# Reordering the head preparation in the last turn of a layer stack, with borrowed cleared buffers, and four rotary sums on another engine

**Profiler page.** One profiled execution on the slowest core, in us unless ns is written; L12 is line 12 of the kernel. 1 busy time (PEld: TensorE's weight loads), 2 busy tenths in 40 slices (PEclk: granted clock), 3 DMA queues, 4 the chain that ended last, 5 costly groups with the idle time before them and its releaser, 6 DMA issues. The chain is left out here.

```text
span 770.8 us, 20210 instructions; the slowest of 8 cores (766.0 to 770.8 us)
## 1 busy us (share of the span) xinstructions
PE 627.3 (81%) x7800; PEld 398.1 (52%) x7800; DVE 596.5 (77%) x1262; ACT 441.9 (57%) x855; POOL 461.4 (60%) x552
## 2 busy tenths in 40 slices
PE   9205559999999999999899999976567878795994
PEld 7105326565656565665556565644333445563563
DVE  3999379899898989898899889877487666652445
ACT  2020257687787868787777768773456555562320
POOL 3930598888888897989798888840345051500000
PEclk9756799999999999999999999998577989998898
DMA  4800001010500151043105100010060000000000
GB/s 107 255 21 0 0 1 50 2 51 26 163 26 27 36 153 51 2 106 83 51 20 155 40 27 26 26 28 23 9 165 10 1 0 2 2 2 1 1 0 15
DMA packets 33682, 34.02 MB, mean 44 GB/s; under 512 B 6577, under 2 KB 26034, under 8 KB 33586
## 3 DMA queue, kind: packets, MB, share of 16 engines
q1 hardware_dynamic: 32864, 32.37, 15.5%
q10 hardware_dynamic: 722, 0.35, 0.3%
HBM read 21.44 MB, written 0.26 MB: 28 GB/s over the span
## 5 line engine op out<-in xcount | busy, mean ns | idle before, releaser
L913 POOL TENSOR_TENSOR stack_rn<-stack_ss,all_neg_half 128x8 f32<-128x8 f32 x96 | 166.4, 1738 | 15.9 <-DVE stack_ss L1155 15.9
L919 POOL TENSOR_TENSOR stack_t<-stack_qc,turned_sinq 128x256 f32<-128x256 f32 x192 | 140.6, 758 | 30.9 <-ACT stack_qc L964 29.9
L1030 PE MATMUL stack_q_ps<-early_wqk,stack_XT 128*128 128x512 f32 x192 | 104.8, 632 | 7.8 <-DVE stack_qk L1174 7.2
L977 ACT COPY early_QK<-stack_tr_ps 128x512 f32<-128x512 f32 x96 | 56.9, 593 | 52.2 <-PE stack_tr_ps L1042 48.7
L1042 PEld LDWEIGHTS stack_tr_ps<-all_first_ident,stack_qk 128*128 128x128 f32 x384 | 45.9, 143 | 54.8 <-issue 29.6
L1042 PE MATMUL stack_tr_ps<-all_first_ident,stack_qk 128*128 128x128 f32 x384 | 61.3, 283 | 13.0 <-DVE stack_qk L1174 12.1
L1155 DVE TENSOR_REDUCE stack_ss<-stack_sq 128x8 f32<-128x512 f32 x96 | 65.0, 677 | 8.2 <-ACT stack_sq L960 7.5
L960 ACT ACTIVATE stack_sq<-stack_q_ps 128x512 f32<-128x512 f32 x96 | 58.6, 610 | 5.8 <-PE stack_q_ps L1030 5.8
L964 ACT COPY stack_qc<-stack_q_ps 128x512 f32<-128x512 f32 x96 | 56.0, 598 | 9.6 <-PE stack_q_ps L1030 9.0
L924 POOL TENSOR_TENSOR stack_t<-stack_t 128x512 f32<-128x512 f32 x48 | 61.1, 1273 | 0.0
L990 ACT COPY early_PT<-stack_s_ps 64x512 f32<-64x512 f32 x96 | 55.7, 581 | 7.0 <-PE stack_s_ps L1068 5.9
(11 more groups left out here) (328 smaller groups left out, 1531.3 us busy)
## 6 DMA issues: line engine op xcount, KB each, us to landing
stack_V<-stack_V SPq DMA_DIRECT2D x24, 384.0 KB, 3.4
early_wqk<-in_wqkv SPq DMA_DIRECT2D x12, 512.0 KB, 6.6
early_wv<-in_wqkv SPq DMA_DIRECT2D x6, 512.0 KB, 8.0
early_wo<-in_wo SPq DMA_DIRECT2D x6, 512.0 KB, 10.4
early_w<-in_w SPq DMA_DIRECT2D x6, 341.0 KB, 8.6
stack_V<-stack_V SPq DMA_DIRECT2D x24, 64.0 KB, 3.2
early_w<-in_w SPq DMA_DIRECT2D x6, 192.0 KB, 7.2
late_moe_w_g<-in_moe_w_g SPq DMA_DIRECT2D x1, 1024.0 KB, 13.0
```

The costliest lines, as they stand in the source:

```text
L913: pool.tensor_tensor(rn[:, n, :], ss[:, n, :], neg_half[:, 0:8], ALU.pow).then_inc(rn_made.sem, 1)
L919: last = pool.tensor_tensor(o, x, s, ALU.mult)
L977: copy(QK[:, :, 2 * g:2 * g + 2, W + t * P:W + (t + 1) * P], tr_ps[:].rearrange("p (z c) x -> p z c x", z=2)) \
L1030: mm(bank(i, step, n)[:], hT(n % 2), wqk[:, p, n // 2].rearrange("p c n -> p (c n)"), start=True, stop=True) \
```

**Starting point.**

| what | value |
|---|---|
| time, median of 3 (lowest to highest) | 772.88 us (772.81 to 772.98) |
| time of the profiled execution | 772.69 us |
| span of its slowest core, core 4 (the trace shown here) | 770.8 us |
| busy, share of span: PE, DVE, ACT, POOL | 81%, 77%, 57%, 60% |
| mean granted PE clock, cores 0 to 7 | 0.907 to 0.916 |
| 507 to 512 us: DVE busy | 4.46 of 5.00 us |
| 512 to 520 us: PE, DVE busy | 5.79, 4.64 of 8.00 us |
| 520 to 530 us: PE, DVE busy; PE clock | 6.23, 6.71 of 10.00 us; 0.66 |
| 530 to 540 us: PE, DVE busy; PE clock | 6.72, 7.99 of 10.00 us; 0.97 |
| 540 to 555 us: PE, DVE busy; PE clock | 8.36, 8.27 of 15.00 us; 0.61 |
| 555 to 570 us: PE, DVE busy; PE clock | 8.29, 9.51 of 15.00 us; 0.50 |

**Computes.**

```python
x = L0_attn_y_de                                    # 16 x 256 x 128
x = layernorm(x + L0_attn(x))                       # head mixing with entmax
x = layernorm(x + L0_ffn(x))                        # the layer stack, 6 layers:
    for i in range(6):
        x = attn_layer(shift_tokens(x), ...) + x    # local attention, window 32, 16 heads of 64
        x = ffn_layer(shift_tokens(x), ...) + x     # layer norm, gelu
x = layernorm(x + L1_attn(x))                       # the head stage, 16 heads of 8:
    q = rotary((ln(x) @ q_w + q_b)); k = rotary(...) # rotary radius from x
    qn, kn = ln(q), ln(k)
    a = softmax(qn @ kn.T / sqrt(8)) @ v
x = layernorm(x + L1_ffn(x))                        # rms norm, causal attention, 8 experts
```

**Modification.** In the last turn most "heads" steps get later planned times, the square root, the last products and the splits the latest. The clearing of `head_k` and `V_pad` goes from the head stage into POOL's queue of the last stack turn, into buffers that this turn no longer needs (the odd half of `wqk`, the q half of `QK`); the small rows move there from the first stage. In turn 0 of the stack the four rotary sums of POOL are made by DVE. In the head stage POOL's split of group 2 of the first turn gets an earlier place.

```diff
+        self.head_k = weights["wqk"][:, 1].rearrange("p q c n -> p (q c n)").bitcast(BF16).rearrange("p (h t) -> p h t", h=H)
+        self.V_pad = zeroed.QK[:, 0].rearrange("p a c -> p (a c)")[:, 0:2 * HALVES * H * HP] \
+            .rearrange("p (i t h d) -> p i t h d", i=2, t=HALVES, h=H)
...
+    def keys(self, eng):
+        for g in range(4):
+            eng.memset(self.head_k[:, 4 * g:4 * g + 4, :].bitcast(F32), 0.0).then_inc(self.keys_cleared, 1)
+
+    def values(self, eng):
+        for lo, hi, value in ((0, self.D, 0.0), (self.D, self.D + 1, 1.0), (self.D + 1, self.HP, 0.0)):
+            eng.memset(self.V_pad[:, :, :, :, lo:hi], value).then_inc(self.values_cleared, 1)
...
-        AFTER = {"whole": (0,), "wflip": (0.8,), "result": (1.2,), "x": (1.7,), "x1": (4.4,), "xh": (7.1,), "xT": (7.6,), "xTkeep": (7.7,),
-                 "rad": (8,), "qkv": (9, 10.7), "rope": (12.3, 13.3, 14.3, 15.6, 17), "root": (18.5,), "last": (19.5,), "split": (20.5, 20.6)}
+        AFTER = {"rows": (-5,), "keys": (-4,), "values": (9,),
+                 "whole": (-1.36,), "wflip": (0.85,), "result": (1.15,), "x": (1.35,), "x1": (6.85,), "xh": (7.15,), "xT": (10.35,), "xTkeep": (11.15,),
+                 "rad": (6.95,), "qkv": (11.35, 16.85), "rope": (12, 17.85, 19.95, 20.15, 24.45), "root": (26.05,), "last": (26.55,), "split": (28.75, 28.85)}
...
-                elif step == "add" and n in POOL_ADDS:
+                elif step == "add" and n in POOL_ADDS and i:
                     pool.wait_ge(*t1_made(i, n + 1))
...
+                elif step == "heads keys":
+                    pool.wait_ge(*proj_made(i, CHUNKS))
+                    heads_zeroed.keys(pool)
+                elif step == "heads values":
+                    pool.wait_ge(*s_made(i, SPLITS))
+                    heads_zeroed.values(pool)
...
+                elif step == "add" and n in POOL_ADDS and i == 0:
+                    dve.wait_ge(*t1_made(i, n + 1))
+                    dve.wait_ge(*t2_made(i, n + 1))
+                    tt(slot(n), slot(n), t2[:, n % 2, :], ALU.add).then_inc(pool_added.sem, 1)
...
+        FIRST = {("split", 2): 0.5}
...
-            for g in range(G):
-                pool.memset(head_k[:, 4 * g:4 * g + 4, :].bitcast(F32), 0.0).then_inc(keys_cleared, 1)
...
-            nc.scalar.activation(V_pad[:].rearrange("p i t h d -> p (i t h) d"), bc(ident[:, 0:HP], 1, 2 * HALVES * H), ACT.Copy, scale=0.0) \
-                .then_inc(values_cleared, 1)
-            act.wait_ge(values_cleared, 1)
-            nc.scalar.activation(V_pad[:, :, :, :, D].rearrange("p i t h -> p (i t h)"), ident[:, 0:2 * HALVES * H], ACT.Copy, bias=1.0, scale=0.0) \
-                .then_inc(values_cleared, 1)
```

More of the change, by code:

```diff
@@ L139, in layer_norm, with head_mixer @@
     dve.wait_ge(*rstd_made(turn, 1))
-def head_mixer(nc, a, X, neg_half, first, zeroed, rotary, heads_zeroed, fetch_later):
+def head_mixer(nc, a, X, neg_half, first, zeroed, rotary, fetch_later):
     H, D = 16, 8
@@ L217, in _ @@
             rotary.make(pool)
-            heads_zeroed.make(pool)
             pool.wait_ge(half_made, 1)
@@ L630, with __init__ @@
 class HeadsZeroed:
-    def __init__(self, m, k):
+    H, D, HP = 16, 8, 32
+    def __init__(self, m, k, weights, zeroed):
+        H, HP = self.H, self.HP
         self.k = k
@@ L637, in __init__, with rows @@
         self.chosen = m.sb("chosen", [4, P], BF16)
-        self.rows_made = m.sem("rows_made")
-    def make(self, eng):
+        self.head_k = weights["wqk"][:, 1].rearrange("p q c n -> p (q c n)").bitcast(BF16).rearrange("p (h t) -> p h t", h=H)
+        self.V_pad = zeroed.QK[:, 0].rearrange("p a c -> p (a c)")[:, 0:2 * HALVES * H * HP] \
+            .rearrange("p (i t h d) -> p i t h d", i=2, t=HALVES, h=H)
+        self.rows_made, self.keys_cleared, self.values_cleared = (m.sem(n) for n in ("rows_made", "keys_cleared", "values_cleared"))
+    def rows(self, eng):
         chosen = self.chosen
@@ L722, in fetch_ffn, with layer_stack @@
         queue.dma_start(self["b1"][:, p].rearrange("p c k -> p (c k)"), a["b1"][l]).then_inc(landed, 16)
-def layer_stack(nc, X, X0, neg_half, ident, identb, k, weights, rotary, zeroed, prep, a):
+def layer_stack(nc, X, X0, neg_half, ident, identb, k, weights, rotary, zeroed, heads_zeroed, prep, a):
     H, D, W = 16, 64, 32
@@ L841, in layer_stack @@
         DONE = PERIOD * (TURNS - 1) + AT["keep"][-1] + 0.5
-        AFTER = {"whole": (0,), "wflip": (0.8,), "result": (1.2,), "x": (1.7,), "x1": (4.4,), "xh": (7.1,), "xT": (7.6,), "xTkeep": (7.7,),
-                 "rad": (8,), "qkv": (9, 10.7), "rope": (12.3, 13.3, 14.3, 15.6, 17), "root": (18.5,), "last": (19.5,), "split": (20.5, 20.6)}
+        CLEARING = ("heads rows", "heads keys", "heads values")
+        AFTER = {"rows": (-5,), "keys": (-4,), "values": (9,),
+                 "whole": (-1.36,), "wflip": (0.85,), "result": (1.15,), "x": (1.35,), "x1": (6.85,), "xh": (7.15,), "xT": (10.35,), "xTkeep": (11.15,),
+                 "rad": (6.95,), "qkv": (11.35, 16.85), "rope": (12, 17.85, 19.95, 20.15, 24.45), "root": (26.05,), "last": (26.55,), "split": (28.75, 28.85)}
         ORDER += [(DONE + at, TURNS - 1, "heads " + step, n) for step, row in AFTER.items() for n, at in enumerate(row)]
         ORDER = [s[1:] for s in sorted(ORDER)]
+        assert ORDER.index((0, "add", POOL_ADDS[-1])) < ORDER.index((1, "cos", POOL_ADDS[0]))
         USES = [use for use in ORDER if use[1] in ("proj", "v")]
@@ L934, in _ @@
                     prep.split(nc.gpsimd, 0, n)
-                elif step.startswith("heads ") and step != "heads split":
-                    prep.pool(pool, 0, step[6:])
+                elif step == "heads rows":
+                    heads_zeroed.rows(pool)
+                elif step == "heads keys":
[4 more added lines that the diff above has]
+                    heads_zeroed.values(pool)
+                elif step == "heads x":
+                    prep.pool(pool, 0, "x")
         @block.scalar
@@ L1217, in _ @@
                     tt(XT[:, b, :], XT[:, b, :], y_ps[:, 0:1 + T], ALU.add).then_inc(x_done.sem, 1)
-                elif step == "heads split" and n < prep.DVE_SPLITS:
-                    prep.split(nc.vector, 0, n)
+                elif step == "heads split":
+                    if n < prep.DVE_SPLITS:
+                        prep.split(nc.vector, 0, n)
                 elif step == "heads result":
@@ L1222, in _ @@
                     nc.vector.tensor_copy(X0[:, 0:HALVES, :], tr_ps[:, 0:HALVES, :]).then_inc(out_read.sem, 1)
-                elif step.startswith("heads ") and step != "heads split":
+                elif step.startswith("heads ") and step not in CLEARING:
                     if step == "heads x":
@@ L1294, in head_attention @@
         parts = prep.parts
-        V_pad = m.sb("V_pad", [2, HALVES, H, HP])
+        V_pad, head_k = zeroed.V_pad, zeroed.head_k
         pair_q = m.sb("pair_q", [PAIRS, T], BF16)
-        head_k = m.sb("head_k", [H, T], BF16)
         top = m.sb("top", [G, HALVES, 4])
@@ L1319, in head_attention @@
         TAIL_STEPS = {False: 8, True: 3}
-        keys_cleared, values_cleared, rows_made = m.sem("keys_cleared"), m.sem("values_cleared"), zeroed.rows_made
+        keys_cleared, values_cleared, rows_made = zeroed.keys_cleared, zeroed.values_cleared, zeroed.rows_made
         DVE_SPLITS, dve_split, pool_split = prep.DVE_SPLITS, prep.dve_split, prep.pool_split
@@ L1354, in head_attention @@
             steps["y"] = (24.8,)
-        ORDER = sorted((at + H * i, i, step, n) for i in range(TURNS) for step, row in AT[i >= B].items() for n, at in enumerate(row))
+        FIRST = {("split", 2): 0.5}
+        ORDER = sorted((at + H * i if i else FIRST.get((step, n), at), i, step, n)
+                       for i in range(TURNS) for step, row in AT[i >= B].items() for n, at in enumerate(row))
         ORDER = [(i, step, n, i >= B) for _, i, step, n in ORDER if i or (step not in PREPARATION and (step != "split" or n >= prep.EARLY_SPLITS))]
@@ L1546, in _ @@
                     if i == 0:
-                        dve.wait_ge(values_cleared, 2)
+                        dve.wait_ge(values_cleared, 3)
                     nc.vector.tensor_copy(V_pad[:, i % 2, :, 0:KV[causal], 0:D], heads(prep.qkv[:, :, qk_n * D:QKV[causal]], KV[causal])) \
@@ L1812, in build @@
             zeroed = Zeroed(early)
-            heads_zeroed = HeadsZeroed(early, stack)
+            heads_zeroed = HeadsZeroed(early, stack, weights, zeroed)
             prep = HeadPrep(nc, early, X, X0, neg_half, ident, {False: rotary})
@@ L1828, in build @@
                 rotations = RotaryTables(turned, a, stack)
-                head_mixer(nc, a, X, neg_half, first, zeroed, rotations, heads_zeroed, fetch_stack)
-                layer_stack(nc, X, X0, neg_half, ident, identb, stack, weights, rotations, zeroed, prep, a)
+                head_mixer(nc, a, X, neg_half, first, zeroed, rotations, fetch_stack)
```

(1 more changed line is left out.)

**Predicted.** DVE and PE were taken to set the pace in the last stack turn. Gains of 0.2 (stack end), 0.7 (head stage) and 0.5 us (POOL's sums) made 1.4 us off 772.88: 771.5 us, range 769.2 to 773.4.

**Outcome.** About level: a run takes 0.38% less time than it did.

The changed kernel took 770.26 us (median of 6 runs) against 772.93 us before; the ratio is 0.9962, with a 95% interval of 0.9951 to 0.9972, so 2.9 us faster (2.2 to 3.8). In one of the six runs of each kernel the cores of one die were granted a lower clock and took some 30 us longer; the ratio leaves these two out.

The account below looks back on a forecast made before the run.

Parts of the forecast that it names:

- 2.4 us earlier at the output projection: Last stack turn: head-stage work moved behind the chain, also out of PE's and ScalarE's queues, starts the output projection an estimated 2.4 us earlier.
- forecast 1.6: Last stack turn: moving half a normalization and its sums from ahead of DVE's probability scaling frees about 1.6 us there.
- Another 1.2 us: Last stack turn: freed DVE queues ahead of the turn's own normalization give 1.2 us more.
- The square root, table load and products, 1.5 us on the path: After the last gelu: table load of 1.28 us and DVE's reciprocal with two products delay the last sum by 1.5 us.
- The split, 1.9 us new: First four heads' split, 3.7 us, now between last sum and last copy; covers some 2 us of flips, 1.9 us new.
- The stack ends 0.2 us earlier: End of the last stack turn: net of the earlier chain and the later tail, about 0.2 us earlier.
- 3.6 us gained up to the last gelu: Last stack turn: 2.4 us at the output projection and 1.2 us ahead of the normalization, about 3.6 us earlier.
- 3.4 us given back: Tail behind the last gelu: 1.5 us for root, table load and products, and 1.9 us for the split.
- 0.7 us at the head stage's start: Head stage: without ScalarE's 1.91 us clearing, its first copies no longer start some 0.7 us after the flips; 0.7 us gained.
- 0.5 us from POOL's sums in turn 0: First stack turn: DVE makes POOL's sums of 1.28 us at 0.7 us each; some 0.5 us remain as gain.

**Why the prediction was right in its direction and half in its size.**

The forecast was 771.5 us, 1.4 us less, and faster as the likeliest class; it came to 2.9 us less. The direction was right, but the sum was composed wrongly: the main cause of the gain had no term in it. In the profiled executions the parts that did have a term came to 0.3 us together (0.47 us longer, 0.70 and 0.11 us shorter) instead of 1.4 us; that the time still fell into the forecast range is owed to the part that was missed, and so to luck.

- **The main cause, missed.** The change also moves three small row tiles of the head stage out of POOL's queue in the first stage. The forecast took that for idle POOL time and gave it nothing. But POOL's sums for them ran beside DVE's work on the path: a scaling took 0.92 us instead of 0.20 us and the subtraction behind it 2.77 us instead of 1.89 us, and the stack started 1.62 us later than it does without. With this part alone in the kernel before, the time fell by 1.7 us (ratio 0.9978, 0.9968 to 0.9988); with the sums put back into the first stage of the changed kernel, but later, the stack started at 83.04 us again. The row that told it was in the trace before: 0.92 us for 64 elements per partition.
- The Trainium skill, page "SBUF — State Buffer", section "SBUF: two separate sides", says that VectorE and GpSimd share a pair of SBUF ports as an exclusive lock, held for a whole instruction, while the other engine waits, and that a VectorE instruction takes part in it when it runs in a mode that uses both ports, or when it has two operands in SBUF and the GpSimd instruction reads SBUF too. The trace agrees: DVE's scaling ended 0.05 us behind the end of POOL's sum, and a DVE product with an operand in PSUM kept its 0.69 us beside such a sum. When the sums ran beside DVE's two scans, each of two sums (2.56 and 2.90 us) and two DVE instructions (3.06 and 1.88 us) ended about its own undisturbed length behind the end of the other engine's; this fits a lock for which both engines queue, but the lock itself is not seen in a trace.
- **"2.4 us earlier at the output projection": mis-sized, 0.9 us.** The first half was right: DVE's sums came 1.8 us earlier behind the maxima (forecast 1.6). Then ACT's two copies of the other sequence, planned ahead of the last store of q and k, delayed that store by 0.8 us; put behind it, the store came 0.86 us sooner and the projection 1.4 us sooner, the rest being PE's clock. And PE's clock stayed low for longer on five of eight cores. In both kernels PE comes out of its idle time (4.25 us before, 3.66 us after) at the lower clock, and the next part's 32 products take 1.96 to 1.98 us on every core. In the kernel before the two parts behind it took 1.15 us each on every core; in the changed kernel one or both took 1.47 to 1.98 us on these five cores, which needed 10.10 to 10.35 us from the first flip to the projection, where the other three needed 8.98 us.
- **"Another 1.2 us" ahead of the turn's own normalization: right, a little low.** From the sum behind the projection to the normalized x it took 3.28 us instead of 4.81 us, 1.5 us less.
- **The square root, table load and products, 1.5 us on the path: right.** From the last hh to the last sum 3.57 us instead of 2.11 us: 1.46 us more. The table load took 1.28 us as in the kernel before. The Trainium skill, page "ScalarE: Activation LUTs", section "What ACT_TABLE_LOAD costs", has 1283 ns for the load, which the trace confirms, and with a drain about 2.66 us for a switch; here the next function began 1.31 us after the gelu had ended, so the measurement decides for the load alone.
- **The split, 1.9 us new: right, in two parts.** The copy came 1.45 us later behind the last sum, and the next stage another 0.58 us later, since it waited for POOL's split, not for DVE's copy. POOL's part was not in the forecast, and the forecast's own terms, 3.7 us less the 2 us that it covers, make 1.7 us.
- **"The stack ends 0.2 us earlier": not seen.** The forecast had 3.6 us gained up to the last gelu and 3.4 us given back. In the profiled executions 3.0 us were gained (38.47 us from the last scaling of q and k to the last gelu, 35.43 us now) and 3.5 us given back, and the last turn came out 0.5 us longer. What is given back is the same in every execution; what is gained moves with PE's clock: in three more profiled kernels with the new planned times it was 2.8 to 3.9 us. So the sign stays open. With the old planned times and the rest of the change the kernel took 769.38 us (ratio 0.995, 0.993 to 0.997): the gain does not need the new times.
- **0.7 us at the head stage's start: right there, but not free.** The first maximum came 2.76 us behind the first transposes, 3.46 us before; with the clearing put back it was 3.46 us again on all cores. The clearing costs 0.2 to 0.4 us in the last turn instead, where it holds up DVE.
- **0.5 us from POOL's sums in turn 0: not decided.** The sums on DVE bring the fifth scaling of q and k of that turn 1.0 us forward, but the stretch through the stack up to turn 10 changed by 0.1 us, and with POOL's sums put back it did not change by more than 0.15 us. Executions differ by 0.6 us in that stretch, so neither 0 nor 0.5 us is excluded.
- **Not forecast, and not all explained: 1.2 us in the rest.** Three of the eight cores finished 208.6 to 208.8 us behind their first maximum, the others 211.3 to 212.9 us. The short ones had full clock between two stretches where the others fell; the windows from 585 to 592 us show it, core 0 (208.57 us) and core 1 (212.87 us). In them the three short cores have a clock of 1.00, the five others 0.53 to 0.79, and the eight of the kernel before 0.50 to 0.86:

```profile
core 0: us, PE busy (x) PEld busy (x) DVE busy (x) ACT busy (x) POOL busy (x), PEclk, DMA share, GB/s
585.00:592.00 7.00, 5.40 (x47) 2.76 (x44) 4.73 (x14) 4.30 (x13) 6.25 (x20) 1.00 0.01 2
...
core 1: us, PE busy (x) PEld busy (x) DVE busy (x) ACT busy (x) POOL busy (x), PEclk, DMA share, GB/s
585.00:592.00 7.00, 4.75 (x34) 2.82 (x34) 4.57 (x12) 2.99 (x8) 6.21 (x20) 0.79 0.01 2
```

  In the profiled execution of the kernel before all eight cores needed over 211.4 us; with the row tiles alone moved, one core of eight was short, with the old planned times six. It fits that the changed kernel's times scatter (767.92 to 771.0 us) where those of the kernel before lay closer together (772.81 to 773.01 us; 771.27 to 773.18 us in 16 later runs). Since the slowest core counts, only a part of it reaches the time: between those 16 runs and the changed kernel's five the spans fell by 3.5 us on the mean of the cores (768.6 to 765.1 us) and by 2.6 us on the slowest (770.6 to 768.0 us). Why a change makes it more frequent stays open.

**What to carry to other kernels.**

Work on an engine that is idle is not free if it reads or clears SBUF beside DVE's work on the path: look for DVE rows that are too long for their shape (here 0.92 us for 64 elements), and see what POOL does at that moment. When such work is moved, look at DVE in its new place too; here the same sums cost 1.6 us in one place and 0.2 us in the other. Work put behind a stage's own chain has to end before the stage does, on every engine: count the tail after the last own step, the table load and the slowest engine's part of the split included. And in a table of planned times, check for each moved step what stands behind it in the same queue; two copies of 0.4 us ahead of a store cost 0.8 us of the chain. And before a stretch of one execution is called longer or shorter, see how far it moves in executions that leave it alone; here it was 0.5 us to either side.

**What the runs showed of the hardware that was not expected.**

- The contention of POOL and DVE hits both sides, and in turns: a POOL sum of 512 bf16 per partition that took 1.04 us undisturbed took 2.56 or 2.90 us when it started during a DVE scan, and a scan and the instruction after it that started during the sums took 3.06 and 1.88 us instead of 2.27 and 1.23 us. An instruction that was already under way kept its length.
- It also hits instructions without a second tensor beside a POOL memset: in the changed kernel DVE's sum of `rad` with a bias, 128x2 elements, took 1.47 us where it took 0.23 us before; it began 0.44 us after POOL's clearing of `V_pad` and ended with it (timelines of core 4, first before, then after).

```profile
526.17 0.23 DVE L554 TENSOR_SCALAR early_rad<-early_rad,all_rotary_b_rad 128x2 f32<-128x2 f32 x1
```

```profile
523.26 1.89 POOL L661 MEMSET early_QK<- 128x512 f32 x3
...
523.70 1.47 DVE L553 TENSOR_SCALAR early_rad<-early_rad,all_rotary_b_rad 128x2 f32<-128x2 f32 x1
```

- The granted clock, which has two levels, 1.2 and 2.4 GHz (0.50 and 1.00), differed between the cores in the same stretch of the same program: from 520 to 530 us its mean was 0.59 on core 4 and 0.83 on core 1 of the changed kernel, and the same instructions from the first flip to the output projection took 10.10 us on the one and 8.98 us on the other.
